# Returning four pairs of experts to their tokens by fp32 one-hot products instead of three by products in 16-bit parts, with the one-hot maps made earlier

## The chip, the core and the metric

One Trainium2 chip, one core, one launch. The metric is the device time of an execution in microseconds (us); lower is better. All times are of the whole kernel unless a stretch is named. Offsets such as "at 132.14" count from the start of the profiled span.

## What is computed

The reference is one transformer block with adaptive layer norm on 1024 tokens of width 256: normalised and modulated input, causal attention, a second normalisation, and a mixture of experts with a shared expert beside it. What matters here is the end of the mixture:

```
topk_idx, topk_w = _gate(x, gate_w, gate_bias)            # 4 of 32 experts for each of 1024 tokens
buf = zeros((E, CAP, H)).at[flat_e, slot].set(x_rep)      # at most CAP = 64 tokens for each expert
h   = silu(buf @ w1) * (buf @ w3);  ob = h @ w2           # per expert
y   = where(keep, ob[flat_e, slot], 0)                    # back to the tokens
out = (y.reshape(n, K, H) * topk_w).sum(1) + shared       # four contributions for each token
```

Each expert has a list of up to 64 tokens. Its 64 result rows have to come back to those tokens, be added up (up to four for a token) and be scaled by the token's factor.

## The kernel before

The 1024 tokens are NT = 8 tiles of 128; `base` holds the running output, one 128x256 tile for each i. The 32 experts are handled as 16 pairs (PAIRS), two experts of 64 slots on 128 partitions, and the pairs in 8 groups of two (EGROUPS). `slot_token[p, r]` says which token sits in slot p of pair r.

**Two ways back.** The result of pair r is a 128x256 fp32 tile, half of `ob[r // 2 % 4]`, written by VectorE in `expert_evac` (line 1178). For the first BACK = 13 pairs, GpSimd scatters it to rows of the DRAM tensor `results` by an indirect DMA (`give_back`, line 501). `results` has four rows for a token, one for each rank k of its four choices; after all scatters have landed (`wait_returned`, line 367) they are loaded back as `yin[i]`, first halves (ranks 0 and 1) by SP (line 421), second halves by ScalarE's queue (`load_rest`, line 765), eight tiles each. The last three pairs don't go through DRAM. TensorE multiplies a one-hot map (slot to token, 128x128 for each token tile) with their results and accumulates in PSUM (`return_first`, line 1693, for pair 13, and `return_last`, line 1700, for pairs 14 and 15). The maps are bf16, so each fp32 result is split into three bf16 parts: ScalarE casts (lines 761, 764, 772, 775), VectorE subtracts what the cast took (`first_rest_of`, `last_rest_of`, lines 1201 and 1208).

**The sum of the ranks.** For tiles 0, 1, 2, 4 and 6 VectorE adds the four ranks of `yin[i]` (`add_ranks`, line 1251; tile 0 partly by `add_rank`, line 1245) to `base`. For tiles 3, 5 and 7 TensorE adds them with identity products into the same PSUM bank (`add_ranks`, line 1707, four 128x256 fp32 matmuls a tile). VectorE then adds PSUM times the token's scale to `base` (`add_sums`, line 1264), and SP stores the tile (`store`, line 371).

**The order of the work** is written out by hand for each engine, and semaphores join them. TensorE: shared expert, then for each group `expert_up`, `turn_hid` of the group before, `turn_slots` of the next, `expert_down` of the group before (lines 1670 to 1691), then `shared_down(2)`, then the returns (lines 1717 to 1734). VectorE: `slot_index` (line 1045), two `shared_hid`, `shared_add(0)`, then the loop from line 1216, with the maps made inside it (`back_map`, line 1189, in groups 1 to 4; `back_map_first`, line 1196, in groups 5 and 6) and `score_sums` (line 1017, the scale of each token) in group 0; then the splitting and the final sums (lines 1235 to 1284). `slot_evac` (line 1157) turns a group's gathered inputs over to `expert_up`; TensorE waits for it (`slotT_dve`). GpSimd: 16 gathers (line 493) and 13 scatters in one queue.

Of the kernel before, what the change touches and what calls it, by code (L numbers as in the profile page):

```python
# [19 lines left out]
P = 128  # L20
ALU = mybir.AluOpType
# [3 lines left out]
BF16 = mybir.dt.bfloat16  # L25
# [14 lines left out]
def adaln_attention_moe(nc, x, qkv, o_proj, gamma, beta, gate_w, gate_bias, w1, w2, w3,  # L40
                        shared_gate, shared_up, shared_down, c, wmod, out):
    _, N, H = x.shape
# [11 lines left out]
    ROW = H + E  # L54
    BACK = PAIRS - 3
    assert (H, F, FS, CAP, KT, NT, E) == (256, 128, 256, 64, 2, 8, 32)
# [10 lines left out]
    with ExitStack() as ctx:  # L67
# [53 lines left out]
        def take(n):  # L121
# [25 lines left out]

        back = xin[:, 0:4, :].rearrange("p a b -> p (a b)").bitcast(BF16).rearrange("p (r t q) -> p r t q", r=2, t=NT)
        first_parts = xin[:, 4:6, :].rearrange("p a b -> p (a b)").bitcast(BF16)\
            .rearrange("p (m n) -> p m n", n=H)[:, 0:3]  # L150
        last_parts = h2T[:, 1, 0:768].bitcast(BF16).rearrange("p (m n) -> p m n", m=3)
        hot2 = xin[:, 4, 0:TB * E].bitcast(F16).rearrange("p (t e k) -> p t e k", t=TB, k=2)
# [7 lines left out]

        back_first = w13_sb[:, 16].rearrange("p w k f -> p (w k f)").bitcast(BF16).rearrange("p (t q) -> p t q", t=NT)
        first_back, last_back = ob[BACK // 2 % 4][:, H:2 * H], ob[3]
        yin = [w13_sb[:, 2 * i:2 * i + 2].rearrange("p e w k f -> p (e w k f)") for i in range(NT)]
# [135 lines left out]
        back_done = sem("back_done")  # L299
        back_first_done = sem("back_first_done")  # L300
        sum_mm = sem("sum_mm")
        down_mm = sem("down_mm")
        ob_done = sem("ob_done")
        first_parted = sem("first_parted")
        first_rest = sem("first_rest")
        last_parted = sem("last_parted")
        last_rest = sem("last_rest")
        final_done = sem("final_done")
# [23 lines left out]
        SHD_BANK = [bank[b] for b in (6, 2, 1, 0)]  # L332
        SHD_ORDER = [0, 1, 3, 2]
        SUM_ORDER = [0, 1, 2, 4, 6, 3, 5, 7]
        STORE_ORDER = [0, 1, 2, 4, 3, 6, 5, 7]
        ON_DVE = (0, 1, 2, 4, 6)
        SUM_BANK = [bank[b] for b in (2, 4, 3, 5, 7, 1, 6, 0)]
# [38 lines left out]
        def _(sp):  # L376
# [42 lines left out]
            wait_returned(sp)  # L419
            for i in range(NT):  # L420
                sp.dma_start(yin[i][:, 0:2 * H], results_rows[:, i, 0:2 * H]).then_inc(y_loaded[i], 16)
# [99 lines left out]
        def _(act):  # L521
# [228 lines left out]
            for g in range(EGROUPS):  # L750
# [5 lines left out]
                if g >= 2:  # L756
                    act.wait_ge(hid_done, g - 1)
                a.activation(act_h[:, g % 2], bank[4 + g % 2][:, :].rearrange("p (r w f) -> p r w f", r=2, w=2)[:, :, 0, :],
                             ACT.Silu).then_inc(silu_done, 1)
            act.wait_ge(ob_done, BACK + 1)  # L760
            a.copy(first_parts[:, 0], first_back).then_inc(first_parted, 1)
            hid_evac(EGROUPS - 1)
            act.wait_ge(first_rest, 1)
            a.copy(first_parts[:, 1], first_back).then_inc(first_parted, 1)
            def load_rest(first, end):
                for i in range(first, end):
                    act.dma_start(yin[i][:, 2 * H:], results_rows[:, i, 2 * H:]).then_inc(y_rest_loaded[i], 16)

            act.wait_ge(ob_done, PAIRS)
            wait_returned(act)  # L770
            load_rest(0, 1)
            a.copy(last_parts[:, 0], last_back).then_inc(last_parted, 1)
            load_rest(1, 3)
            act.wait_ge(last_rest, 1)
            a.copy(last_parts[:, 1], last_back).then_inc(last_parted, 1)
            load_rest(3, NT)

        @block.vector
        def _(dve):
# [370 lines left out]
            place_slots(2)  # L1150
            shared_hid(0, 1)
            slot_index()
            shared_hid(1, 0)
            shared_hid(1, 1)
            shared_add(0)

            def slot_evac(g):
                dve.wait_ge(slotT_mm, g + 1)
                v.tensor_scalar(slotT[:, 1, 256 * g:256 * g + 256], bank[1][:, 0:256],
                                modc[:, 0, 1:2], modc[:, 1, 1:2], ALU.mult, ALU.add).then_inc(slotT_dve, 1)  # L1160
# [27 lines left out]

            def back_map(i):

                for r in range(2):
                    last = v.tensor_scalar(back[:, r, i, :], count_f[:, :], float(P * i),
                                           slot_token[:, BACK + 1 + r:BACK + 2 + r], ALU.add, ALU.is_equal)
                last.then_inc(back_done, 1)

            def back_map_first(i):

                v.tensor_scalar(back_first[:, i, :], count_f[:, :], float(P * i),
                                slot_token[:, BACK:BACK + 1], ALU.add, ALU.is_equal).then_inc(back_first_done, 1)

            def first_rest_of(n):

                dve.wait_ge(first_parted, n)
                with nc.allow_low_precision("third of three 16-bit parts"):
                    v.tensor_tensor(first_back if n == 1 else first_parts[:, 2], first_back, first_parts[:, n - 1],
                                    ALU.subtract).then_inc(first_rest, 1)

            def last_rest_of(n):

                dve.wait_ge(last_parted, n)  # L1210
                with nc.allow_low_precision("third of three 16-bit parts"):
                    v.tensor_tensor(last_back if n == 1 else last_parts[:, 2], last_back, last_parts[:, n - 1],
                                    ALU.subtract).then_inc(last_rest, 1)

            slot_evac(0)
            for g in range(EGROUPS - 1):
                slot_evac(g + 1)
                if g == 0:
                    shared_add(1)
                expert_hid(g)  # L1220
                scores_of_slots(g)
                if g == 0:
                    score_sums()
                else:
                    expert_evac(g - 1)
                if 1 <= g < 5:
                    back_map(2 * g - 2)
                    back_map(2 * g - 1)
                elif g >= 5:
                    for i in range(4 * g - 20, 4 * g - 16):  # L1230
                        back_map_first(i)
            scores_of_slots(EGROUPS - 1)
            expert_evac(EGROUPS - 2)
            expert_hid(EGROUPS - 1)
            first_rest_of(1)
            first_rest_of(2)
            expert_evac(EGROUPS - 1)
            shared_add(3)
            last_rest_of(1)
            shared_add(2)  # L1240
            last_rest_of(2)
            dve.wait_ge(base_done, NB)
            dve.wait_ge(scale_done, 1)

# [42 lines left out]
        def _(pe):  # L1287
# [404 lines left out]

            def return_first(i):

                for m in range(3):
                    t.matmul(SUM_BANK[i][:, 0:H], back_first[:, i, :], first_parts[:, m], start=(m == 0), stop=False)

            def return_last(i):

                for r in range(2):  # L1700
                    for m in range(3):
                        last = t.matmul(SUM_BANK[i][:, 0:H], back[:, r, i, :], last_parts[:, m, H * r:H * r + H],
                                        start=False, stop=(i in ON_DVE and r == 1 and m == 2))
                if i in ON_DVE:
                    last.then_inc(sum_mm, 1)
# [10 lines left out]

            pe.wait_ge(back_first_done, NT)
            pe.wait_ge(back_done, NT)
            pe.wait_ge(first_rest, 2)
            pe.wait_ge(hidT_done, EGROUPS)  # L1720
            for i in (0, 1, 3, 2, 6):
                return_first(i)
            pe.wait_ge(ob_done, PAIRS)
            return_first(4)
            pe.wait_ge(last_rest, 2)
            for i in (0, 1, 2, 4, 3, 6):
                return_last(i)
            pe.wait_ge(base_done, NB)
            for i in (5, 7):
                return_first(i)  # L1730
                return_last(i)
            add_ranks(3)
            add_ranks(5)
# [27 lines left out]
```

## Time and profile before

| | us |
|---|---|
| median of 3 executions | 151.67 (150.92 to 152.44) |
| the profiled execution, its own time | 153.48 |
| the profiled execution, span from first to last instruction | 151.7 |

The rows further down are of the profiled execution, whose time is its span and 1.78 us around it. An entry such as "L1450" is a line of the kernel. A matmul on fp32 operands appears as two records in the trace, one on bf16 operands as one. Records of one engine overlap, so the time that a series takes is read from start to start.

### The profile page before, as it was taken

How to read it: one execution, taken by the hardware profiler on the slowest of the kernel's cores; microseconds unless marked ns; L12 is line 12 of the kernel's file. 1: busy time of each engine (PE TensorE's matmuls, PEld its weight loads, DVE VectorE, ACT ScalarE, POOL GpSimd, SP SyncE). 2: the span in 40 equal slices, each digit the busy share in tenths (PEclk: the TensorE clock that was granted, in tenths of full speed). 3: DMA queues.
4: the chain of work that ended last, by engine and by line, in shares of the span. 5: the costliest groups of instructions: out<-in, count | busy, mean ns of one | idle time of the engine just before them, and what ended most of it. 6: DMA issues, size and time to landing. Idle time of an engine off the chain costs nothing.

```text
span 151.7 us, 2802 instructions
## 1 busy us (share of the span) xinstructions
PE 143.6 (95%) x937; PEld 104.2 (69%) x937; DVE 112.2 (74%) x394; ACT 65.3 (43%) x173; POOL 48.6 (32%) x71
## 2 busy tenths in 40 slices
PE   7979999999999999999999999999999999999981
PEld 7946637648667667489888878855666656778750
DVE  2758889988998649679875992427778879575993
ACT  3125773378252542974995981032433332220000
POOL 7500000629913000000300005777777777200000
PEclk9999999999999999999999999999999999999998
DMA  4999999999999999700200301454434111289973
GB/s 109 284 345 377 421 422 387 359 348 348 348 351 349 349 348 349 244 8 0 79 0 0 121 0 43 113 114 125 103 93 100 48 62 55 65 251 339 397 285 104
DMA packets 22801, 31.28 MB, mean 206 GB/s; under 512 B 2146, under 2 KB 18056, under 8 KB 22787
## 3 DMA queue, kind: packets, MB, share of 16 engines
q1 hardware_dynamic: 20210, 25.62, 50.2%
q0 software_dynamic: 1424, 3.39, 8.3%
q10 hardware_dynamic: 1152, 2.10, 3.8%
q8 instruction: 7, 0.11, 0.3%
q14 instruction: 8, 0.06, 0.1%
HBM read 23.65 MB, written 8.13 MB: 209 GB/s over the span
## 4 chain that ended last, share of the span: by engine, by line
PE 59%; DVE 18%; DMA 9%; SPq 5%; issue 4%; ACT 2%; DVEq 0%; ACTq 0%
PE bank L1643 9%; PE bank L1450 7%; PE score_pair L1502 6%; DMA w_sb<-in_L_attn_o_proj_dram 5%; DMA w_sb<-results 5%; PE score_pair L1428 4%; PE score_pair L1424 4%; PE bank L1665 4%; PE bank L1300 4%; PE bank L1502 4%; PE score_pair L1300 3%; PE bank L1437 2%; PE score_pair L1627 2%; PE score_pair L1450 2%; PE score_pair L1656 2%
## 5 line engine op out<-in xcount | busy, mean ns | idle before, releaser
L496 POOL DMA_INDIRECT arena<-token_rows,gather_idx x16 | 16.0, 1003 | 10.4 <-DVE gather_idx L1050 5.8
L1643 PE MATMUL bank<-w_sb,arena 128*64 128x256 f32 x128 | 17.0, 387 | 0.0
L1450 PE MATMUL bank<-arena 128*128 128x256 f32 x56 | 13.7, 382 | 0.2 <-ACT arena L598 0.2
L469 POOL TENSOR_TENSOR base<-aT,mod 128x256 f32<-128x256 f32 x8 | 5.8, 724 | 24.2 <-DVE aT L861 20.4
L505 POOL DMA_INDIRECT results<-arena,res_idx x11 | 11.2, 1018 | 3.4 <-issue 2.7
L1643 PEld LDWEIGHTS bank<-w_sb,arena 128*64 128x64 f32 x128 | 8.4, 136 | 5.2 <-issue 2.1
L1450 PEld LDWEIGHTS bank<-arena 128*128 128x128 f32 x56 | 10.1, 190 | 2.3 <-issue 1.3
L589 ACT ACTIVATE prob<-score_pair,nmax 128x128 f32<-128x128 f32 (+7 forms) x8 | 5.9, 742 | 11.6 <-DVE nmax L934 11.5
L1428 PE MATMUL score_pair<-arena 128*128 128x512 f32 (+3 forms) x24 | 10.2, 504 | 0.0
L1424 PE MATMUL score_pair<-arena 128*128 128x512 f32 (+3 forms) x24 | 9.8, 490 | 0.0
L484 POOL DMA_INDIRECT first_row<-results,first_idx x1 | 1.2, 1242 | 23.6 <-DVE rows L960 23.6
L1665 PE MATMUL bank<-w_sb,prob 128*64 128x256 f32 x64 | 8.3, 381 | 0.0
L746 ACT COPY prob<-score_pair 128x256 f32<-128x256 f32 x8 | 3.0, 372 | 12.4 <-PE score_pair L1656 12.4
L1313 PE MATMUL score_pair<-ones_bf 128*128 128x98 bf16 x94 | 7.0, 266 | 1.1 <-POOL ones_bf L429 1.1
L625 ACT ACTIVATE h2T<-bank,modc 128x128 f32<-128x128 f32 x16 | 6.3, 449 | 3.9 <-PE bank L1458 3.9
L739 ACT ACTIVATE arena<-score_pair,modc 128x256 f32<-128x256 f32 x8 | 4.5, 563 | 7.4 <-PE score_pair L1627 7.0
L1300 PE MATMUL score_pair<-arena,w_sb 128*128 128x512 f32 x16 | 7.3, 597 | 0.3 <-issue 0.3
L1313 PEld LDWEIGHTS score_pair<-ones_bf 128*128 128x128 bf16 x94 | 6.9, 134 | 1.1 <-POOL ones_bf L429 1.1
L1300 PE MATMUL bank<-arena 128*128 128x256 f32 x32 | 7.5, 383 | 0.0
L933 DVE TENSOR_REDUCE bmax<-score_pair 128x1 f32<-128x128 f32 (+7 forms) x8 | 6.0, 751 | 1.7 <-PE score_pair L1428 1.7
L1300 PEld LDWEIGHTS bank<-arena 128*128 128x128 f32 x32 | 5.8, 190 | 0.7
L1300 PE MATMUL score_pair<-shd_sb,aT 128*128 128x256 f32 x24 | 6.3, 393 | 0.0
(223 smaller groups left out, 333.3 us busy)
## 6 DMA issues: line engine op xcount, KB each, us to landing
w_sb<-in_L_ffn_w_dram SPq DMA_DIRECT2D x12, 1024.0 KB, 12.0
results<-prob SPq DMA_DIRECT2D x1, 4096.0 KB, 16.1
w_sb<-results SPq DMA_DIRECT2D x8, 256.0 KB, 8.2
w_sb<-results ACTq DMA_DIRECT2D x8, 256.0 KB, 9.1
token_rows<-rows SPq DMA_DIRECT2D x8, 144.0 KB
xin<-in_L_attn_x_dram SPq DMA_DIRECT2D x4, 256.0 KB, 6.7
w_sb<-in_L_wmod_dram SPq DMA_DIRECT2D x1, 1024.0 KB, 10.6
out_dram<-base SPq DMA_DIRECT2D x8, 128.0 KB, 1.8
```

Of the source, the lines that this page charges most:

```text
L496: nc.gpsimd.indirect_dma_start(out=slot_in[:, r, :], out_offset=None, in_=rows_d, in_offset=bass.IndirectOffsetOnAxis(ap=gather_idx[:, r:r ...
L505: nc.gpsimd.indirect_dma_start(out=results_d, out_offset=bass.IndirectOffsetOnAxis(ap=res_idx[:, r:r + 1], axis=0), in_=ob[g % 4][:, (r % ...
L625: last = a.activation(h2T[:, k, P * i:P * i + P], ring_bank(f"x{i}")[:, P * k:P * k + P], ACT.Identity, bias=modc[:, 1, k:k + 1], scale=mo ...
L933: chain(v.tensor_reduce(bmax[:, i:i + 1], score_pair[i % 2][:, 0:n], AX_X, ALU.max))
L1300: last = t.matmul(dst, lhsT, rhs, start=(n == 0), stop=(n == len(terms) - 1))
L1313: t.matmul(bank[1][:, 0:98], ones_bf[:, :], ones_bf[:, 0:98], start=True, stop=True)
L1424: t.matmul(dst[:, 0:w], qT[:, 0, P * i:P * i + P], xnT[:, 0, 512 * b:512 * b + w], start=True, stop=False)
L1428: last = t.matmul(dst[:, 0:w], qT[:, 1, P * i:P * i + P], xnT[:, 1, 512 * b:512 * b + w], start=False, stop=True)
L1450: last = t.matmul(PV_BANK[i][:, 0:H], probT[:, i % 2, j, :], vo[:, j, :], start=(j == 0), stop=(j == i))
L1502: last = t.matmul(SH_BANK[key][:, 256 * c:256 * c + 256], w[:, k, P * ft:P * ft + P], h2T[:, k, 512 * half + 256 * c:512 * half + 256 * c ...
L1643: last = t.matmul(bank[4 + g % 2][CAP * side:CAP * side + CAP, 2 * F * r:2 * F * r + 2 * F], slotT[:, k, CAP * e:CAP * e + CAP], w13_sb[:, ...
L1665: last = t.matmul(bank[6 + g % 2][CAP * side:CAP * side + CAP, H * r:H * r + H], hidT[:, g % 2, r, CAP * side:CAP * side + CAP], w2_sb[:, ...
```

## The change

Pairs 12 to 15 come back by one-hot products (BACK = PAIRS - 4), and pairs 0 to 11 by scatters. Maps and results stay fp32, with no splitting: the ScalarE casts and VectorE subtractions go. All 32 maps (4 pairs by 8 tiles, fp32 in four homes that are free by then) are made by `back_map(n, first, end)`: 14 of them and `score_sums` ahead of the first `slot_evac` (where `score_sums` leaves the loop's group 0), six between the first and the second `slot_evac`, four in group 0, and eight in groups 1 to 3. TensorE returns the tiles after `shared_down(2)` in the order 0, 1, 2, 4, 6, 3, 5, 7, with four fp32 matmuls for each, and adds the ranks of 3, 5 and 7 as before. ScalarE issues its loads as soon as the scatters have landed, where it waited for the last results before.

```
-    BACK = PAIRS - 3
+    BACK = PAIRS - 4
...
+        back = [home.rearrange("p (t q) -> p t q", t=NT)
+                for home in (xin_flat[:, 0:N], xin_flat[:, N:2 * N], h2T[:, 1, :], rows_flat[:, 0:N])]
...
-            act.wait_ge(ob_done, BACK + 1)
-            a.copy(first_parts[:, 0], first_back).then_inc(first_parted, 1)
             hid_evac(EGROUPS - 1)
-            act.wait_ge(first_rest, 1)
-            a.copy(first_parts[:, 1], first_back).then_inc(first_parted, 1)
...
-            act.wait_ge(ob_done, PAIRS)
             wait_returned(act)
-            load_rest(0, 1)
-            a.copy(last_parts[:, 0], last_back).then_inc(last_parted, 1)
-            load_rest(1, 3)
-            act.wait_ge(last_rest, 1)
-            a.copy(last_parts[:, 1], last_back).then_inc(last_parted, 1)
-            load_rest(3, NT)
+            for i in Y_ORDER:
+                act.dma_start(yin[i][:, 2 * H:], results_rows[:, i, 2 * H:]).then_inc(y_rest_loaded[i], 16)
...
+            def back_map(n, first, end):
+                for i in range(first, end):
+                    v.tensor_scalar(back[n][:, i, :], count_f[:, :], float(P * i),
+                                    slot_token[:, BACK + n:BACK + n + 1], ALU.add, ALU.is_equal).then_inc(back_done, 1)
             slot_index()
+            dve.wait_ge(slot_done, 1)
+            back_map(0, 0, 4)
+            score_sums()
             shared_hid(1, 0)
+            back_map(0, 4, 8)
             shared_hid(1, 1)
+            dve.wait_ge(scale_done, 1)
+            back_map(1, 0, 4)
             shared_add(0)
+            back_map(1, 4, 6)
...
             slot_evac(0)
+            back_map(1, 6, 8)
+            back_map(2, 0, 4)
             for g in range(EGROUPS - 1):
                 slot_evac(g + 1)
                 if g == 0:
+                    back_map(2, 4, 8)
                     shared_add(1)
                 expert_hid(g)
                 scores_of_slots(g)
-                if g == 0:
-                    score_sums()
-                else:
+                if g >= 1:
                     expert_evac(g - 1)
-                if 1 <= g < 5:
-                    back_map(2 * g - 2)
-                    back_map(2 * g - 1)
-                elif g >= 5:
-                    for i in range(4 * g - 20, 4 * g - 16):
-                        back_map_first(i)
+                if g == 1:
+                    dve.wait_ge(rows_stored, 16 * (NT + 1))
+                    back_map(3, 0, 2)
+                elif g == 2:
+                    back_map(3, 2, 5)
+                elif g == 3:
+                    back_map(3, 5, 8)
...
             expert_hid(EGROUPS - 1)
-            first_rest_of(1)
-            first_rest_of(2)
             expert_evac(EGROUPS - 1)
             shared_add(3)
-            last_rest_of(1)
             shared_add(2)
-            last_rest_of(2)
...
+            def return_slots(i):
+                for r in range(BACK, PAIRS):
+                    last = t.matmul(SUM_BANK[i][:, 0:H], back[r - BACK][:, i, :],
+                                    ob[r // 2 % 4][:, H * (r % 2):H * (r % 2) + H],
+                                    start=(r == BACK), stop=(i not in ON_PE and r == PAIRS - 1))
...
+            pe.wait_ge(back_done, NT * (PAIRS - BACK))
             pe.wait_ge(hidT_done, EGROUPS)
-            for i in (0, 1, 3, 2, 6):
-                return_first(i)
             pe.wait_ge(ob_done, PAIRS)
-            return_first(4)
-            pe.wait_ge(last_rest, 2)
-            for i in (0, 1, 2, 4, 3, 6):
-                return_last(i)
+            return_slots(0)
+            return_slots(1)
+            return_slots(2)
+            return_slots(4)
+            return_slots(6)
+            return_slots(3)
+            add_ranks(3)
             pe.wait_ge(base_done, NB)
-            for i in (5, 7):
-                return_first(i)
-                return_last(i)
-            add_ranks(3)
+            return_slots(5)
+            return_slots(7)
             add_ranks(5)
             add_ranks(7)
```

## Rows read from the trace of the kernel before

**Rows 1.** The page: the chain that ended last, shares of the span by engine.

```profile
PE 59%; DVE 18%; DMA 9%; SPq 5%; issue 4%; ACT 2%; DVEq 0%; ACTq 0%
```

**Rows 2.** Chain of waits, the end: start us, us, engine, tile, line.

```profile
131.23 0.89 DVE aT L1185 x2
132.14 0.34 ACTq L767
132.53 7.00 DMA w_sb<-results
139.63 0.70 DVE w_sb L1259
...
149.03 0.39 DVE base L1267
```

**Rows 3.** Timeline from 128 on: start, us, engine line op tiles xcount [idle before].

```profile
131.11 2.00 PE L1300 MATMUL score_pair<-shd_sb,aT 128*128 128x256 f32 x8
...
132.94 0.49 PE L1696 MATMUL score_pair<-xin,w_sb 128*128 128x256 bf16 x3
...
137.27 2.13 PE L1702 MATMUL bank<-h2T,xin 128*128 128x256 bf16 x18
...
137.92 0.43 DVE L1255 TENSOR_TENSOR w_sb<-w_sb 128x256 f32<-128x256 f32 x1 [1.77 <-DMA w_sb<-results]
...
145.20 3.16 PE L1713 MATMUL score_pair<-w_sb,ident 128*128 128x256 f32 x12 [0.66 <-DMA w_sb<-results]
...
148.56 0.87 DVE L1267 SCALAR_TENSOR_TENSOR base<-score_pair,scale,base 128x256 f32<-128x256 f32 x2
```

**Rows 4.** Timeline: GpSimd's last two scatters, and SP's loads of the results.

```profile
127.53 0.99 POOL L505 DMA_INDIRECT results<-arena,res_idx  x1 [0.30 <-issue]
...
128.82 1.17 POOL L505 DMA_INDIRECT results<-arena,res_idx  x1 [0.30 <-issue]
...
131.57 4.97 SPq L421 DMA_DIRECT2D w_sb<-results  x8
```

**Rows 5.** Chain of waits, attention: a back-to-back run of fp32 matmuls.

```profile
73.13 3.45 PE score_pair L1450 x16
```

**Rows 6.** Groups by line, 132 to 150: xcount, busy us, mean ns, idle before.

```profile
L1713 PE MATMUL score_pair<-w_sb,ident 128*128 128x256 f32 x16 | 4.2, 392 | 0.7 <-DMA w_sb<-results 0.7
...
L1713 PE MATMUL bank<-w_sb,ident 128*128 128x256 f32 x8 | 2.2, 393 | 0.3 <-DMA w_sb<-results 0.3
```

**Rows 7.** Timeline of VectorE and TensorE, 94 to 104, around the first group.

```profile
94.65 0.69 DVE L1062 TENSOR_TENSOR aT<-prob,bank 128x512 f32<-128x512 f32 x1 [2.31 <-PE bank L1502]
...
96.11 1.89 PE L1300 MATMUL bank<-shd_sb,aT 128*128 128x256 f32 x8
...
96.38 0.69 DVE L1062 TENSOR_TENSOR aT<-prob,score_pair 128x512 f32<-128x512 f32 x1 [1.04 <-PE score_pair L1502]
...
98.03 0.69 DVE L1067 TENSOR_TENSOR base<-bank,base 128x512 f32<-128x512 f32 x1 [0.97 <-PE bank L1300]
...
98.64 0.53 DVE L1159 TENSOR_SCALAR arena<-score_pair,modc 128x256 f32<-128x256 f32 x1
...
99.32 1.08 PE L1643 MATMUL bank<-w_sb,arena 128*64 128x256 f32 x8
...
103.10 0.69 DVE L1067 TENSOR_TENSOR base<-score_pair,base 128x512 f32<-128x512 f32 x1 [1.53 <-PE score_pair L1300]
```

**Rows 8.** Timeline of VectorE: score_sums from first to last, and four maps.

```profile
104.42 0.43 DVE L1020 TENSOR_TENSOR xin<-mask_bf,rows 128x256 f32<-128x256 bf16 x1
...
105.54 0.20 DVE L1023 RECIPROCAL scale<-ssum 128x8 f32<-128x8 f32 x1
...
108.12 0.87 DVE L1192 TENSOR_SCALAR xin<-count_f,slot_token 128x128 bf16<-128x128 f32 x4
```

**Rows 9.** Lines 903 and 847: ns min/median/max, first and last start us.

```profile
L903 DVE TENSOR_SCALAR mod<-mod x2: 284/285/286, 21.9 to 46.3; 128x256 f32<-128x256 f32 x2
L847 DVE TENSOR_SCALAR aT<-xin,rstd,nmr x2: 406/410/414, 7.4 to 7.7; 128x256 f32<-128x256 f32 x2
```

More of the change, by code:

```diff
@@ L146, in adaln_attention_moe @@
         hidT = prob[:, 1, 0:512].rearrange("p (b r s) -> p b r s", b=2, r=2)
[L148 to L151, printed above, removed]
+        xin_flat, rows_flat = xin[:, :, :].rearrange("p i h -> p (i h)"), rows[:, :, :].rearrange("p i c -> p (i c)")
+        back = [home.rearrange("p (t q) -> p t q", t=NT)
+                for home in (xin_flat[:, 0:N], xin_flat[:, N:2 * N], h2T[:, 1, :], rows_flat[:, 0:N])]
         hot2 = xin[:, 4, 0:TB * E].bitcast(F16).rearrange("p (t e k) -> p t e k", t=TB, k=2)
@@ L159, in adaln_attention_moe @@
         hotx = xin[:, 7, 0:TB * TOPK * E // 2].bitcast(F16).rearrange("p (t e k) -> p t e k", t=TB, k=TOPK)
-        back_first = w13_sb[:, 16].rearrange("p w k f -> p (w k f)").bitcast(BF16).rearrange("p (t q) -> p t q", t=NT)
-        first_back, last_back = ob[BACK // 2 % 4][:, H:2 * H], ob[3]
         yin = [w13_sb[:, 2 * i:2 * i + 2].rearrange("p e w k f -> p (e w k f)") for i in range(NT)]
@@ L299, in adaln_attention_moe @@
         back_done = sem("back_done")
-        back_first_done = sem("back_first_done")
         sum_mm = sem("sum_mm")
@@ L303, in adaln_attention_moe @@
         ob_done = sem("ob_done")
[L304 to L307, printed above, removed]
         final_done = sem("final_done")
@@ L333, in adaln_attention_moe @@
         SHD_ORDER = [0, 1, 3, 2]
+        Y_ORDER = [0, 1, 2, 3, 4, 5, 6, 7]
         SUM_ORDER = [0, 1, 2, 4, 6, 3, 5, 7]
         STORE_ORDER = [0, 1, 2, 4, 3, 6, 5, 7]
-        ON_DVE = (0, 1, 2, 4, 6)
+        ON_PE = (3, 5, 7)
         SUM_BANK = [bank[b] for b in (2, 4, 3, 5, 7, 1, 6, 0)]
@@ L419, in _ @@
             wait_returned(sp)
-            for i in range(NT):
+            for i in Y_ORDER:
                 sp.dma_start(yin[i][:, 0:2 * H], results_rows[:, i, 0:2 * H]).then_inc(y_loaded[i], 16)
@@ L759, in _ @@
                              ACT.Silu).then_inc(silu_done, 1)
-            act.wait_ge(ob_done, BACK + 1)
-            a.copy(first_parts[:, 0], first_back).then_inc(first_parted, 1)
             hid_evac(EGROUPS - 1)
-            act.wait_ge(first_rest, 1)
-            a.copy(first_parts[:, 1], first_back).then_inc(first_parted, 1)
-            def load_rest(first, end):
-                for i in range(first, end):
-                    act.dma_start(yin[i][:, 2 * H:], results_rows[:, i, 2 * H:]).then_inc(y_rest_loaded[i], 16)
-            act.wait_ge(ob_done, PAIRS)
-            wait_returned(act)
-            load_rest(0, 1)
-            a.copy(last_parts[:, 0], last_back).then_inc(last_parted, 1)
-            load_rest(1, 3)
-            act.wait_ge(last_rest, 1)
-            a.copy(last_parts[:, 1], last_back).then_inc(last_parted, 1)
-            load_rest(3, NT)
+            wait_returned(act)
+            for i in Y_ORDER:
+                act.dma_start(yin[i][:, 2 * H:], results_rows[:, i, 2 * H:]).then_inc(y_rest_loaded[i], 16)
         @block.vector
@@ L1187, in expert_evac @@
                                            op0=ALU.mult, op1=ALU.mult).then_inc(ob_done, 1)
[L1189 to L1213, printed above, removed]
             slot_evac(0)
+            back_map(1, 6, 8)
+            back_map(2, 0, 4)
             for g in range(EGROUPS - 1):
@@ L1234, in _ @@
             expert_hid(EGROUPS - 1)
-            first_rest_of(1)
-            first_rest_of(2)
             expert_evac(EGROUPS - 1)
             shared_add(3)
-            last_rest_of(1)
             shared_add(2)
-            last_rest_of(2)
             dve.wait_ge(base_done, NB)
-            dve.wait_ge(scale_done, 1)
             def add_rank(i, k):
@@ L1691, in _ @@
             shared_down(2)
[L1693 to L1704, printed above, removed]
+            def return_slots(i):
+                for r in range(BACK, PAIRS):
+                    last = t.matmul(SUM_BANK[i][:, 0:H], back[r - BACK][:, i, :], ob[r // 2 % 4][:, H * (r % 2):H * (r % 2) + H],
+                                    start=(r == BACK), stop=(i not in ON_PE and r == PAIRS - 1))
+                if i not in ON_PE:
                     last.then_inc(sum_mm, 1)
@@ L1715, in add_ranks @@
                 last.then_inc(sum_mm, 1)
-            pe.wait_ge(back_first_done, NT)
-            pe.wait_ge(back_done, NT)
-            pe.wait_ge(first_rest, 2)
+            pe.wait_ge(back_done, NT * (PAIRS - BACK))
+            pe.wait_ge(hid_done, EGROUPS)
             pe.wait_ge(hidT_done, EGROUPS)
-            for i in (0, 1, 3, 2, 6):
-                return_first(i)
             pe.wait_ge(ob_done, PAIRS)
-            return_first(4)
-            pe.wait_ge(last_rest, 2)
-            for i in (0, 1, 2, 4, 3, 6):
-                return_last(i)
+            return_slots(0)
[5 more added lines that the diff above has]
+            add_ranks(3)
             pe.wait_ge(base_done, NB)
-            for i in (5, 7):
-                return_first(i)
-                return_last(i)
-            add_ranks(3)
+            return_slots(5)
+            return_slots(7)
             add_ranks(5)
```

## The prediction

> **What bounds the kernel now.** I read the page first, and there the chain that ended last: it lies on TensorE for 59% of the span, but VectorE holds 18% and transfers 9%, so the stages have different limits [rows 1]. The chain's end says which stage the change touches. VectorE writes the last results (L1185) from 131.23; ScalarE's queue issues its first load of scattered results at 132.14; the chain then sits 7.00 us in loads, and from 139.63 it runs through VectorE's sums to the last one at 149.03 [rows 2]. So the tail, some 20 us, is bounded by loads and then VectorE. TensorE has slack there: its last rank products, from 145.20, waited 0.66 us for loads, and were over at 148.36 (145.20 and 3.16) while VectorE was still at its own tiles and did the last two sums at 148.56 [rows 3]. I then read the timeline for what starts these loads: GpSimd's scatters run one behind the other, 1.29 us from start to start, the last at 128.82, and SP's loads start at 131.57, 1.58 after its end at 129.99 [rows 4]. The reader is to see a tail of three strands (loads, VectorE, TensorE) of which TensorE is the one with room, and how much room it has decides the case.
>
> **TensorE's returns.** The old ones are 9 bf16 matmuls a tile, 72 in all. Eighteen of them took 2.13 us with 0.27 for the last to run out, so one follows another after 0.109 us [rows 3], and 72 cost 7.9 us. The new ones are 4 fp32 matmuls a tile, 32 in all, of the same 128x256 shape. An fp32 matmul is two records: the rank products of three tiles, 12 matmuls, are 16 and 8 records [rows 6]. Sixteen such records take 3.45 us in attention, 0.216 each [rows 5], and eight give the same when the last record's 0.38 is left out, (1.89 - 0.38) / 7 [rows 6, 7]. So a new matmul costs 0.431 us, four times an old one, and 32 cost 64 x 0.2157 = 13.8 us. Fewer than half as many matmuls, but 5.9 us more of TensorE. The rank products stay at 24 x 0.2157 = 5.2 us.
>
> **Where they start.** The fp32 splitting that held back the old returns of pairs 14 and 15 is gone, but the new ones all wait for the last results, which VectorE has finished at 132.12 (131.23 and 0.89) [rows 2], and stand behind `shared_down(2)`, whose eight records start at 131.11 and let the next in at 131.11 + 8 x 0.2157 = 132.84 [rows 3]. The old ones started at 132.94 [rows 3]: nothing is won here. Old, 13.1 us of work were spread over 132.94 to 148.36, 15.4 us, with waits for the splitting and the loads. New, 64 + 24 = 88 records run without a gap: 132.84 + 18.98 = 151.82. I look for a wait among them and find none that counts: ranks are wanted after 48 records (tile 3, 143.2), after 72 (tile 5, 148.4) and 80 (tile 7, 150.1). Old, the 12 records from 145.20 were the last of the 24, so tile 3's had been issued before, and all were over at 148.36 [rows 3]; the loads now start earlier.
>
> **From there to the end.** VectorE's sum starts 0.2 us after the last record has been let through (eight records from 96.11 give 97.83, VectorE starts at 98.03) [rows 7]: 152.02, and one sum is 0.48, to 152.50. Old, the last two sums ended at 148.56 + 0.87 = 149.43 [rows 3], and the span 2.27 us later; that is the store, and stays. 152.50 + 2.27 = 154.77, or +3.07.
>
> **VectorE and ScalarE in the tail.** They lose casts and subtractions, and the loads start earlier. One scatter less takes away 1.29 us and the 0.18 by which the last one was longer than the one before it [rows 4], so loads would start at about 130.1, SP's 1.5 and ScalarE's 2.0 us earlier. VectorE waited for the first tile's second half until 137.92 and then had work to 149.43, 11.5 us [rows 3]; from 135.9 on it would be done at 147.4. All of it now lies beside TensorE's 19 us, so I cost it at nothing. It is what comes next if TensorE were faster (first rival).
>
> **Ahead of the experts.** VectorE has holes of 2.31, 1.04 and 0.97 us before the three steps that wait for the shared expert [rows 7]. Four maps take 0.87 us, 0.20 from start to start; score_sums lasts from 104.42 to 105.74, 1.32 us [rows 8]. Four maps and score_sums are 2.19 and fit the first hole, four maps fit each of the others. The two maps behind `shared_add(0)` don't: `slot_evac(0)` starts right behind it at 98.64 and ends at 99.17, and TensorE's `expert_up(0)` starts 0.15 later, at 99.32 [rows 7]. Two maps push both by 0.40. This is not taken up later: the next hole on TensorE's way is where VectorE waits 1.53 us for TensorE itself, until 103.10 [rows 7], and that shifts along. The next six maps, 1.3 us, lie in VectorE's hole before the second `slot_evac`, and the eight in the loop replace 24. Bounds: nothing if `expert_up(0)` is really released by something else, 0.9 if each of the 14 maps counts with a full 0.28 instead of 0.20 (0.13 + 0.08 + 0.15 of overflow, and 0.56). I take 0.40, the value of rows 8, whose operation differs only in the type written.
>
> On these maps the Trainium skill bears (VectorE: DVE Perf Modes, "The perf-mode tier table"): an fp32 `tensor_scalar` with both sides in SBUF runs at twice the elements per cycle. The trace agrees for constants, 0.285 us for 256 elements at L903, but not where the scalars are read per partition, 0.410 at L847 [rows 9]; a map has one scalar of each kind. By the rule, an estimate from these two rows, a map is 0.06 shorter, two cost 0.28 and the sum falls by 0.12; by L847 it stays.
>
> **The sum.** 3.07 + 0.40 = 3.47 us on the profiled execution: a span of 155.2, its own time 153.48 + 3.47 = 157.0. That execution lies 1.8 above the median of the runs, and the added work is TensorE's, which doesn't depend on it, so I put the difference on the median: 151.67 + 3.47 = 155.1 us, 2.3% slower.
>
> **Rivals.**
> 1. *The tail stays with loads and VectorE, and gains: faster.* If the returns fit beside VectorE's sums, the earlier loads decide: VectorE ends at 147.4 instead of 149.43 and the time is 151.67 - 2.0 = 149.7. For it: the chain's end lies on these two now [rows 2], and both get a start 1.5 to 2 us earlier. Against: TensorE must be through by about 146.9, so 44 matmuls in the 13.7 us from 133.2, under 0.31 us each; every fp32 row of this shape says 0.43 [rows 5 to 7]. 6%.
> 2. *Part of both: no change that can be told.* A measurement of this kernel tells about 1%, 1.5 us, from no change (its three runs span as much). To stay below 153.2 my sum would have to be 1.9 too large: an fp32 pace of 0.39 with a one-hot weight, or the 0.40 gone and 1.5 more. Nothing in the rows gives it. 8%.
> 3. *Slower by more.* The old tail waits 7.00 us for loads [rows 2], the new one doesn't. If the profiled execution's 1.8 us over the median were slow loads, the usual old tail is shorter and the new one is not: up to 5.3 more than before, 156.9. And 14 maps at their upper bound give 155.6. 12%.
> 4. *The scatters don't end earlier.* GpSimd's queue may refill the gap with longer steps. Then the loads come as they did, and since tile 3's ranks are wanted late the forecast stays. It is in the likeliest case.
>
> **Chances and range.** The forecast 74%, rival 1 6%, rival 2 8%, rival 3 12%. Faster by over 1% is rival 1, 0.06; within 1% rival 2, 0.08; slower the rest, 0.86. The range leaves out rival 1 and most of rival 2 and takes in rival 3 and the bounds: at the low end no cost of the maps, 154.7, less the 0.7 by which a run lies below the median, and some of rival 2, so 153.4; at the high end 156.9.
>
> **What would show it.** Right: 64 records of about 0.38 us and 0.216 apart at `return_slots`, TensorE busy without a gap from about 133.2 to 152.2, VectorE idle before its last two sums and waiting there for TensorE; loads issued near 130.1 on both queues and all landed before they are wanted; `expert_up(0)` at about 99.7. Wrong: two records closer than 0.216, returns that start before 132.8, VectorE busy to the end, or TensorE waiting for loads.

## The result, and the profile after

The changed kernel takes 156.51 us (median of 10, 156.25 to 156.97), the kernel before 152.01 in the same series (median of 10, 150.92 to 152.70). The ratio is 1.0308 with a 95% interval of 1.0281 to 1.0336: 4.5 us slower. The profiled execution of the changed kernel has a span of 155.3 us, 3.6 more than the 151.7 of the one before; its own time is 157.03.

The page of the changed kernel, TensorE's line and the chain that ended last by engine, against [rows 1]:

```profile
PE 148.7 (96%) x929; PEld 109.4 (70%) x929; DVE 111.9 (72%) x398; ACT 63.5 (41%) x169; POOL 47.5 (31%) x70
...
PE 70%; DVE 13%; DMA 5%; SPq 5%; issue 3%; ACT 2%; DVEq 0%
```

TensorE's share of the chain rose from 59 to 70%, and the shares of VectorE and of transfers fell from 18 to 13 and from 9 to 5. Where the old chain ended in 7.00 us of loads and then VectorE [rows 2], the new one stays on TensorE up to the last sum. The chain of waits of the changed kernel, its end (start, us, engine, tile, line; L1264 is the shared expert, L1660 the returns, L1671 the rank products):

```profile
131.71 1.92 PE score_pair L1264 x8
133.63 1.73 PE score_pair L1660 x8
135.36 1.73 PE bank L1660 x8
137.09 1.73 PE score_pair L1660 x8
138.81 5.18 PE bank L1660 x24
143.99 1.73 PE bank L1671 x8
145.72 3.45 PE score_pair L1660 x16
149.17 3.47 PE score_pair L1671 x16
152.66 0.48 DVE base L1231
```

Every group of eight records takes 1.73 us, 0.216 for each, and each group starts where the one before it lets it in. The 64 records of L1660 and the 24 of L1671 are the whole tail. The timeline of the same stretch shows the two strands that were late before [rows 3, 4] (SPq and ACTq are the issues on SP's and on ScalarE's queue):

```profile
130.21 3.82 SPq L414 DMA_DIRECT2D w_sb<-results  x8
130.22 3.97 ACTq L756 DMA_DIRECT2D w_sb<-results  x8
...
133.47 1.03 PE L1660 MATMUL score_pair<-arena,xin 128*128 128x256 f32 x4
...
135.44 0.43 DVE L1219 TENSOR_TENSOR w_sb<-w_sb 128x256 f32<-128x256 f32 x1
...
145.76 0.48 DVE L1231 SCALAR_TENSOR_TENSOR base<-bank,scale,base 128x256 f32<-128x256 f32 x1 [2.57 <-PE bank L1671]
...
150.94 0.48 DVE L1231 SCALAR_TENSOR_TENSOR base<-score_pair,scale,base 128x256 f32<-128x256 f32 x1 [2.60 <-PE score_pair L1671]
152.66 0.48 DVE L1231 SCALAR_TENSOR_TENSOR base<-score_pair,scale,base 128x256 f32<-128x256 f32 x1 [1.24 <-PE score_pair L1671]
```

Both queues now load from 130.2. VectorE takes up the first tile's second half at 135.44 without a wait, where it had waited until 137.92 [rows 3]. Then it waits three times for TensorE, 6.4 us in all: the earlier loads are there and buy nothing.

### The profile page after: what moved, and what is told of

Read it like the earlier page. It is cut to its first block, busy times and chain, and to the rows that moved or that the text cites. A ratio compares the mean times of both kernels' runs of the same rounds, so it can differ in the third digit from the quotient of the medians.

```text
span 155.3 us, 2785 instructions
## 1 busy us (share of the span) xinstructions
PE 148.7 (96%) x929; PEld 109.4 (70%) x929; DVE 111.9 (72%) x398; ACT 63.5 (41%) x169; POOL 47.5 (31%) x70
## 4 chain that ended last, share of the span: by engine, by line
PE 70%; DVE 13%; DMA 5%; SPq 5%; issue 3%; ACT 2%; DVEq 0%
PE bank L1607 9%; PE bank L1414 7%; PE score_pair L1466 6%; DMA w_sb<-in_L_attn_o_proj_dram 5%; PE score_pair L1660 4%; PE bank L1660 4%; PE score_pair L1392 4%; PE score_pair L1388 4%; PE bank L1629 4%; PE bank L1264 4%; PE bank L1466 4%; PE score_pair L1264 3%; PE bank L1401 2%; PE score_pair L1671 2%; PE score_pair L1414 2%
## 5 line engine op out<-in xcount | busy, mean ns | idle before, releaser
L498 POOL DMA_INDIRECT results<-arena,res_idx x10 | 10.0, 997 | 3.1 <-issue 2.1
L1264 PE MATMUL score_pair<-arena,w_sb 128*128 128x512 f32 x16 | 7.3, 597 | 0.3 <-issue 0.3
L1264 PE MATMUL bank<-arena 128*128 128x256 f32 x32 | 7.5, 382 | 0.0
L1167 DVE TENSOR_TENSOR h2T<-h2T,bank 128x256 f32<-128x256 f32 x8 | 3.4, 420 | 5.7 <-ACT h2T L751 5.7
L1264 PEld LDWEIGHTS bank<-arena 128*128 128x128 f32 x32 | 5.8, 190 | 0.7
```

The source lines that it names most:

```text
L498: nc.gpsimd.indirect_dma_start(out=results_d, out_offset=bass.IndirectOffsetOnAxis(ap=res_idx[:, r:r + 1], axis=0), in_=ob[g % 4][:, (r % ...
L1264: last = t.matmul(dst, lhsT, rhs, start=(n == 0), stop=(n == len(terms) - 1))
```

## The experiments

Ratios of the experiments are to the kernel before, run on the same chip in the same series.

### The two maps ahead of the first group

```
             shared_add(0)
-            back_map(1, 4, 6)
...
             slot_evac(0)
-            back_map(1, 6, 8)
+            back_map(1, 4, 8)
```

> The two maps of back_map(1, 4, 6) move behind the first slot_evac; nothing else changes. Theory A (TensorE's work alone sets the time from the first expert group to the end, so what delays that group is paid in full): TensorE's 0.41 us wait for slot_evac at the first expert_up goes and the time falls by 0.4 us, 155.3 to 154.9 in the span. Rival B (the wait is taken up in a later gap): no change, the last sum stays where it is to 0.1 us.

First the place in the changed kernel, timeline (L1135 are the maps, L1152 is `slot_evac(0)`):

```profile
98.18 0.69 DVE L1047 TENSOR_TENSOR base<-bank,base 128x512 f32<-128x512 f32 x1 [0.18 <-PE bank L1264]
...
98.78 0.47 DVE L1135 TENSOR_SCALAR xin<-count_f,slot_token 128x128 f32<-128x128 f32 x2
...
99.86 1.08 PE L1607 MATMUL bank<-w_sb,arena 128*64 128x256 f32 x8 [0.41 <-DVE arena L1152]
```

Then with the maps behind, timeline:

```profile
98.33 0.69 DVE L1047 TENSOR_TENSOR base<-bank,base 128x512 f32<-128x512 f32 x1 [0.18 <-PE bank L1263]
...
98.94 0.53 DVE L1151 TENSOR_SCALAR arena<-score_pair,modc 128x256 f32<-128x256 f32 x1
...
99.62 1.08 PE L1606 MATMUL bank<-w_sb,arena 128*64 128x256 f32 x8
```

From `shared_add(0)` to the first `expert_up` it is 99.86 - 98.18 = 1.68 us with the maps between them and 99.62 - 98.33 = 1.29 with them behind, the 1.29 of the kernel before (99.32 - 98.03 [rows 7]). So the two maps cost 0.39 us there, and TensorE's wait of 0.41 is gone. The time is 156.33, ratio 1.0268 (1.0219 to 1.0317): on the side of theory A, but the interval overlaps that of the changed kernel, so that it reaches the end in full isn't settled by the time. In the two profiles it does: the last sum stands at 152.43 against 152.66, and the stretch ahead of the maps is 0.15 us later here (98.33 against 98.18), so from there to the last sum it is 0.38 us less.

### Four rank products less

```
-        ON_PE = (3, 5, 7)
+        ON_PE = (5, 7)
...
             return_slots(3)
-            add_ranks(3)
...
+            add_ranks(3)
             add_sums(3)
```

The first of the two lines is TensorE's, the second VectorE's.

> Tile 3's four rank products go from TensorE to VectorE. Theory A: 8 records of 0.216 us less on TensorE, and VectorE has the 1.6 us in its waits: the time falls by 1.7. Rival C (VectorE and loads set the end): it rises by up to 1.6.

155.00 us, ratio 1.0188 (1.0132 to 1.0244), against 1.0308: 1.2% of 152, 1.8 us (1.5 by the medians), for 8 records of 0.216, which are 1.73. VectorE, with 1.6 us more to do, still ended in a wait for TensorE. Theory A holds, and rival C, by which the time would have risen, falls.

### Three pairs in place of four

```
-    BACK = PAIRS - 4
+    BACK = PAIRS - 3
...
-                if g == 1:
-                    dve.wait_ge(rows_stored, 16 * (NT + 1))
-                    back_map(3, 0, 2)
...
```

> The changed kernel with BACK = PAIRS - 3: three pairs by fp32 products, the fourth scattered again, all else as changed. Theory A: 16 records less on TensorE, 3.45 us, and the loads 1.3 us later don't matter: the time falls by 3.3 to 3.5, to about 153.1, near the kernel before. Rival C (the fourth pair is bought for earlier loads, which are worth something): it falls by 2 or less.

153.47 us, ratio 1.0089 (1.0052 to 1.0126): 2.2% or 3.3 us under the changed kernel (3.0 by the medians), for 16 records, 3.45 us. The fourth pair alone is thus two thirds to three quarters of the loss. The chain of waits of this kernel, its end:

```profile
134.71 7.09 DMA w_sb<-results
141.84 1.99 PE bank L1664 x8
143.84 2.59 PE score_pair L1653 x12
146.43 3.47 PE score_pair L1664 x16
```

Here the loads are back on the chain: TensorE's rank products (L1664) waited for tile 3's half. In this profile the loads started late, at 133.39; if it is typical, three fp32 pairs are about where TensorE and the loads meet.

### One bf16 part, without and with TensorE kept busy

```
-        back = [home.rearrange("p (t q) -> p t q", t=NT)
+        back = [home.bitcast(BF16)[:, 0:N].rearrange("p (t q) -> p t q", t=NT)
...
+                    dst = ob[g % 4].bitcast(BF16) if 2 * g >= BACK else ob[g % 4]
...
```

> The results of pairs 12 to 15 and their maps are written as bf16, so that a return is one bf16 matmul: this leaves out all that a bf16 loses, and is no version to use. TensorE's returns fall from 64 x 0.216 = 13.8 to 32 x 0.109 = 3.5 us. Theory A: TensorE leaves the end; VectorE, which had 6.4 us of waits in the tail, runs through and ends at about 146.7, so the span falls by about 6.0 to 149.3. Rival C (loads and VectorE set the end already, the matmuls lie beside them): under 1 us.

The median of four is 152.51. The one execution with a mean granted clock of 1.0 took 149.26 us, 7.2 us under the changed kernel's median; the other three, with clocks of 0.977 to 0.989, took 151.98 to 154.10, still 2.4 us or more under it. So rival C, with under 1 us, falls, and theory A's 6.0 lies between these. Timeline of one of the three, then its stretches of 1 us (us, busy time of PE, PEld, DVE, ACT, POOL, granted clock, DMA share, GB/s):

```profile
139.58 2.61 PE L1672 MATMUL bank<-w_sb,ident 128*128 128x256 f32 x8 [4.13 <-DMA w_sb<-results]
```

```profile
139.00:140.00 1.00, 0.42 (x2) 0.39 (x3) 0.96 (x3) 0.00 (x0) 0.00 (x0) 1.00 1.07 410
140.00:141.00 1.00, 1.00 (x6) 0.90 (x5) 0.93 (x3) 0.00 (x0) 0.00 (x0) 0.91 1.06 387
141.00:142.00 1.00, 1.00 (x4) 0.55 (x4) 1.00 (x2) 0.00 (x0) 0.00 (x0) 0.50 1.04 392
...
144.00:145.00 1.00, 1.00 (x5) 0.83 (x5) 0.97 (x2) 0.00 (x0) 0.00 (x0) 0.88 0.63 219
```

With its returns done early, TensorE stood 4.13 us in tile 3's rank products, waiting for loads. When it went on, the granted clock fell to 0.50, its level of 1.2 GHz, for some 3 us. The next run filled that wait with throw-away matmuls:

```
             return_slots(3)
+            pe.wait_ge(base_done, NB)
+            for _ in range(80):
+                t.matmul(SUM_BANK[5][:, 0:P], ones_bf[:, :], ones_bf[:, :], start=True, stop=True)
             add_ranks(3)
```

> e2_one_part (the same precision left out) with 80 throw-away bf16 matmuls between the last return and tile 3's rank products, where TensorE had waited 4.13 us before its granted clock fell to half. Theory G (the fall of the clock behind that wait is what made three of four executions of e2 slow): clock 1.0 in all executions, time 149.3 to 150.3, and no spread of 5 us. Rival (the loads vary by themselves): the spread of 149 to 154 stays.

The clock was 1.0 in seven of eight executions and 0.998 in the other: with the wait filled it doesn't fall. The time didn't follow: 152.37 (150.87 to 153.43), ratio 1.0020 (0.9975 to 1.0064). Theory G is right on the clock and wrong on the time: at a full clock the executions still differ by 2.6 us, and none reaches 149.26. The throw-away matmuls hold tile 3's rank products until 140.39, so they may cost something themselves; no run tells. What bounds the kernel then is in its timeline, where VectorE runs with one wait of 0.83 us from 134.23 to 146.84, and TensorE's last rank products wait for loads:

```profile
145.26 1.99 PE L1672 MATMUL score_pair<-w_sb,ident 128*128 128x256 f32 x8 [0.32 <-DMA w_sb<-results]
...
147.29 0.48 DVE L1232 SCALAR_TENSOR_TENSOR base<-score_pair,scale,base 128x256 f32<-128x256 f32 x1 [0.46 <-PE score_pair L1672]
```

So with ten microseconds of TensorE's returns taken away, this kernel is level with the kernel before, at the next limit: loads and VectorE.

### The kernel before, once more

> The kernel before, profiled once more. Its profiled execution had a span of 151.7 where nine others had 149.6 to 151.1. Theory D (its loads were slow, as the third rival had it): this profile has a span of about 150.0, the same TensorE work up to 131, and the first second-half load waited for (137.9 then) lands 1 to 1.7 us earlier. Rival E (the difference lies ahead of the experts): the first expert group starts 1 us or more earlier than 99.3 and the tail is as long as it was.

The span is 150.3 us, the first `expert_up` starts at 99.39 (99.32 in [rows 7]): rival E falls. Timeline of this profile, which has the same lines as [rows 3, 4]:

```profile
132.23 3.85 SPq L421 DMA_DIRECT2D w_sb<-results  x8
132.27 0.34 ACTq L767 DMA_DIRECT2D w_sb<-results  x1
...
136.58 0.42 DVE L1255 TENSOR_TENSOR w_sb<-w_sb 128x256 f32<-128x256 f32 x1
...
145.64 1.99 PE L1713 MATMUL score_pair<-w_sb,ident 128*128 128x256 f32 x8 [0.63 <-DMA w_sb<-results]
...
147.67 0.48 DVE L1267 SCALAR_TENSOR_TENSOR base<-score_pair,scale,base 128x256 f32<-128x256 f32 x1 [0.45 <-PE score_pair L1713]
```

VectorE takes the first tile's second half at 136.58 instead of 137.92, 1.34 us earlier and without a wait, and its last sum ends at 148.15 instead of 149.43. Theory D holds, and the row adds something: SP's loads started 0.66 us later than in the first profile (132.23 against 131.57 [rows 4]) and the half landed earlier all the same. Two things differ: SP's lead over ScalarE's queue, 0.04 us here and 0.57 there, and the time from GpSimd's last scatter (128.88 here) to SP's loads, 3.35 us here and 2.75 there. In this execution the tail ends on loads and TensorE: its last rank products wait 0.63 us for tile 7's ranks, and VectorE's last sum waits for them.

### One scatter less in the old tail

```
-                engine.wait_ge(returned[b], 16 * sum(r // 2 % 4 == b for r in range(BACK)))
+                engine.wait_ge(returned[b], 16 * sum(r // 2 % 4 == b for r in range(BACK - 1)))
...
-                for r in range(2 * g, min(2 * g + 2, BACK)):
+                for r in range(2 * g, min(2 * g + 2, BACK - 1)):
```

> The kernel before with pair 12 neither scattered nor returned: this leaves its contribution out. One part of the change by itself, in the old tail: one scatter less, loads of SP 1.3 us earlier, ScalarE's loads still behind the last results. Theory F (the old tail hangs on loads, so a scatter less is worth something there, and the change has paid for it where it can no longer be cashed): 0.5 to 1.3 us faster than before. Rival (VectorE's sums alone bind): no change within 0.3.

153.45 us, ratio 1.0094 (1.0057 to 1.0130): slower, which neither theory F nor its rival had. Timeline:

```profile
129.86 5.77 SPq L421 DMA_DIRECT2D w_sb<-results  x8
...
132.03 0.34 ACTq L767 DMA_DIRECT2D w_sb<-results  x1
...
138.92 0.42 DVE L1255 TENSOR_TENSOR w_sb<-w_sb 128x256 f32<-128x256 f32 x1 [2.88 <-DMA w_sb<-results]
```

SP's loads are 1.7 us earlier than in [rows 4], ScalarE's are where they were, and VectorE gets the first tile's second half a full microsecond later, at 138.92. From this came theory H: what SP has issued ahead is served before the half that VectorE needs first. It was tried from both sides, with SP made to wait for the last results as ScalarE does:

```
             wait_returned(sp)
+            sp.wait_ge(ob_done, PAIRS)
```

> The kernel before, with SP's loads also behind the last results, so that both queues start together at about 132.1; SP's start is up to 0.6 us later, nothing is earlier. Theory H (first halves of later tiles that SP has issued ahead are served before the first tile's second half, for which VectorE waits, so SP's lead over ScalarE's queue is what costs): not slower than the kernel before, and no wait of VectorE above 0.3 us for the first tile's second half. Rival (an earlier load is a gain on either queue): slower by about 0.5 us.

> e7_before_12_scatters (pair 12's contribution left out) with SP's loads behind the last results too: its lead over ScalarE's queue falls from 2.17 us to nothing. Theory H: the 0.9% that e7 lost come back, 151.8 to 152.2 us, with no wait of VectorE for the first tile's second half. Rival: as slow as e7, 153.4, or slower.

The kernel before with this wait: 152.41, ratio 1.0013 (0.9980 to 1.0046), no change; VectorE doesn't wait for the first tile's second half. Its profile tests little: both queues start there at 133.0, behind the scatters, when the last results had been written by 132.58, so the added wait held nothing back. The twelve-scatter kernel with it: 152.16, ratio 0.9996 (0.9965 to 1.0028), against 1.0094: SP's loads start 2.35 us later and the time falls by 1.0%. Its timeline:

```profile
132.16 0.36 ACTq L768 DMA_DIRECT2D w_sb<-results  x1
132.21 3.90 SPq L422 DMA_DIRECT2D w_sb<-results  x8
...
137.08 0.42 DVE L1256 TENSOR_TENSOR w_sb<-w_sb 128x256 f32<-128x256 f32 x1
```

Theory H's forecast comes true on both, and on the twelve-scatter kernel that is a test. But the added wait changes two things, SP's lead and how early its loads start, and loads are slow without any lead too. Timeline of the kernel with four rank products less, where both queues start together:

```profile
130.08 5.39 SPq L414 DMA_DIRECT2D w_sb<-results  x8
130.09 5.77 ACTq L756 DMA_DIRECT2D w_sb<-results  x8
...
137.72 0.69 DVE L1223 TENSOR_TENSOR w_sb<-w_sb 128x512 f32<-128x512 f32 x1 [0.94 <-DMA w_sb<-results]
```

SP's eight issues take 5.39 us, where they take 3.82 in the changed kernel, and VectorE waits for tile 1. They take 5.82 to 5.98 in three more profiles in which the queues start together: the two with one bf16 part, and the one with GpSimd adding ranks (further down). The three profiles with a lead (0.57 and 2.17 us, and 2.40 with ScalarE's loads late, further down) have 4.97 to 5.77, all others at most 4.36. All seven slow ones start SP's loads 2.4 to 2.8 us after GpSimd's last scatter began; of those that start as soon only two are quick, and the five that start 3.3 us or more after it are all quick. So a lead isn't needed for slow loads. With a lead it is the first tile's second half that comes late, in three of three; whether the lead or the early start costs the time isn't separated by these runs.

### The load order by tile

```
-            for i in range(NT):
+            for i in (0, 1, 2, 4):
                 sp.dma_start(yin[i][:, 0:2 * H], results_rows[:, i, 0:2 * H]).then_inc(y_loaded[i], 16)
+                sp.dma_start(yin[i][:, 2 * H:], results_rows[:, i, 2 * H:]).then_inc(y_rest_loaded[i], 16)
...
-                for i in range(first, end):
+                for i, half in [(i, half) for i in (3, 5, 6, 7) for half in range(2)][first:end]:
...
```

> The kernel before, with SP loading both halves of tiles 0, 1, 2, 4 in this order and ScalarE's queue both halves of 3, 5, 6, 7. Theory H: VectorE's tiles land in the order in which it adds them, it has no wait behind 135.2 and ends at about 147; what is left is TensorE's wait for tile 7's ranks: 0.3 to 1.0 us faster than the kernel before. Rival: ScalarE's queue, which starts later and has the casts between its loads, brings 5 to 7 later than before: slower.

155.84 us, ratio 1.0235 (1.0195 to 1.0275). Timeline:

```profile
140.61 0.69 DVE L1262 TENSOR_TENSOR w_sb<-w_sb 128x512 f32<-128x512 f32 x1 [1.68 <-DMA w_sb<-results]
...
146.58 0.69 DVE L1262 TENSOR_TENSOR w_sb<-w_sb 128x512 f32<-128x512 f32 x1 [1.01 <-DMA w_sb<-results]
```

VectorE waits for tile 1 until 140.61 and for tile 4 until 146.58, about 3 us for each tile. Each queue now brings a tile by itself; before, the two halves of a tile came on two queues side by side. Theory H made a wrong forecast here, and the rival is right on the time but not on the tiles: VectorE waits for SP's. The DMA engines moved 363 to 390 GB/s in each stretch of 1 us from 141 to 146; a tile's 512 KB in 3 us are about 175, an estimate, so SP's queue got about half, and VectorE's tiles came at that pace. That the two halves of a tile have to travel together is a reading of this; no run tests it by itself.

### ScalarE's loads late in the changed kernel

```
+            act.wait_ge(ob_done, PAIRS)
             wait_returned(act)
```

> The changed kernel, with ScalarE's loads behind the last results again, 2 us later (SP leads by 2 us, as in e7). Theory A (TensorE's work sets the tail and the loads have slack): no change within 0.2 us, 156.3 to 156.7, though VectorE now waits for the first tile's second half. Rival C (the loads' time still counts): slower by 1 us or more.

157.27 us, ratio 1.0344 (1.0290 to 1.0397), above the forecast's 156.7; the interval holds the changed kernel's 1.0308, so the 0.2 us can't be told, and rival C's 1 us isn't excluded by the time. The timeline says more:

```profile
138.87 0.43 DVE L1220 TENSOR_TENSOR w_sb<-w_sb 128x256 f32<-128x256 f32 x1 [4.24 <-DMA w_sb<-results]
...
151.89 0.48 DVE L1232 SCALAR_TENSOR_TENSOR base<-score_pair,scale,base 128x256 f32<-128x256 f32 x1 [1.24 <-PE score_pair L1672]
```

VectorE stands 4.24 us for the half and still ends by waiting 1.24 us for TensorE, as in the changed kernel; the span is 154.5.

### GpSimd for the ranks

```
-        ON_PE = (3, 5, 7)
+        ON_PE = ()
+        POOLED = (3, 5, 7, 6)
...
+            for n, i in enumerate(POOLED):
+                g.tensor_tensor(yin[i][:, 0:2 * H], yin[i][:, 0:2 * H], yin[i][:, 2 * H:4 * H], ALU.add)
+                g.tensor_tensor(yin[i][:, 0:H], yin[i][:, 0:H], yin[i][:, H:2 * H], ALU.add)
...
```

> The changed kernel with the two maps behind slot_evac(0) and with the ranks of tiles 3, 5, 7 and 6 added by GpSimd, which is idle in the tail, so that TensorE has the 32 returns alone and VectorE one sum of ranks less; loads in the order 0, 3, 1, 5, 2, 7, 4, 6. Theory A: TensorE's tail is 24 records, 5.2 us, shorter; its last product is let through at about 146.8 and VectorE's last sum ends at 147.5 to 148.5: a span of 150.0 to 150.8, level with the kernel before. Rival (GpSimd and VectorE hold each other up when both add in SBUF): additions on VectorE over 0.8 us or on GpSimd over 2 us, and a span above 152.

156.52 us, ratio 1.0308 (1.0248 to 1.0369): no gain on the changed kernel. Timeline:

```profile
138.59 1.22 POOL L521 TENSOR_TENSOR w_sb<-w_sb 128x256 f32<-128x256 f32 x1
...
141.30 0.79 POOL L521 TENSOR_TENSOR w_sb<-w_sb 128x256 f32<-128x256 f32 x1
141.54 0.48 DVE L1240 SCALAR_TENSOR_TENSOR base<-bank,scale,base 128x256 f32<-128x256 f32 x1
...
142.63 1.27 POOL L518 TENSOR_TENSOR w_sb<-w_sb 128x512 f32<-128x512 f32 x1 [0.54 <-DMA w_sb<-results]
142.67 1.51 DVE L1233 TENSOR_TENSOR w_sb<-w_sb 128x256 f32<-128x256 f32 x1
...
145.87 0.59 PE L1678 MATMUL score_pair<-aT,rows 128*128 128x256 f32 x2
...
151.69 0.87 DVE L1240 SCALAR_TENSOR_TENSOR base<-score_pair,scale,base 128x256 f32<-128x256 f32 x2
```

TensorE is through at about 146.4, as theory A had it, and the gain is taken up, mostly as the rival had it: VectorE's addition, 0.424 us in the changed kernel, lasts 0.83 or 1.51 beside GpSimd's, and VectorE ends at 152.56. Over all its operations the stretching adds up to 4.0 us; a wait of 1.78 us for tile 1's loads, until 138.54, comes on top. It is operations with both operands in SBUF that stretch, though not each time (L1232 kept its 0.69 at 138.54, and GpSimd's addition beside it took 1.22); L1240, with one operand in PSUM, keeps its 0.48 while GpSimd adds. The Trainium skill (VectorE: DVE Perf Modes, "Two Vector instructions with no wait between them") says that an instruction with two SBUF tensors reads the second through an interface shared with GpSimd; the rows of 0.83 and 1.51 us agree.

No version tried is faster than the kernel before.

## Why the prediction was right, and where it was off

The forecast was 155.1, the kernel takes 156.51. Its steps in order:

- **The pace of the returns** was right: 0.216 us a record, 88 of them without a gap, TensorE busy in the whole tail. Removing 8 or 16 records gave 1.8 and 3.3 us back by the ratios, 1.5 and 3.0 by the medians, where their paces make 1.73 and 3.45.
- **Their start** was put at 132.84 plus the 0.40 of the maps, 133.24; the row says 133.47: the stretch ahead of the maps is 0.15 us later (98.18 against 98.03), and the returns start 1.83 us behind `shared_down(2)` (131.64), as the old ones did, and not 1.73. From `shared_down(2)` to the returns nothing was won, as said.
- **The maps ahead of the experts** cost 0.39 where 0.40 was written, and score_sums and the other maps fitted the holes. Of the Trainium skill's rule for fp32 `tensor_scalar`, which the prediction cites, the trace now shows the new map itself: a median of 0.278 us or 0.280, the same as the bf16 map's 0.278 and not 0.06 less. With a scalar read per partition the rule gives no gain here, and the sum without it was the right one.
- **VectorE and the loads** came as said: loads at 130.2, no wait for them, and three waits for TensorE of 6.4 us.
- **The span** was forecast at 155.2 and is 155.3.
- **The step that was off is the last one**, "I put the difference on the median". 3.47 us were worked out on the profiled execution, and 3.6 were found between the two profiled ones; but the medians lie 4.5 apart. The execution profiled before was late in its loads: 137.92 against 136.58 in the second profile, and its span 151.7 against 150.3. The new tail doesn't contain this wait, so the 1.3 us should have been added. Two smaller terms nearly cancel: the median before is 152.01 over ten executions where three gave 151.67, and the execution profiled after lies 0.5 above its median. The late loads were the third rival, at 12%, and it belonged in the sum at least in part: the execution's own time, 1.8 above the median, pointed to it.
- **The first rival** is priced too high. Its price, 2.0 us, was worked out on the same late execution; with TensorE out of the way and its clock held, the one-part kernel was level with the kernel before (1.0020), not 1.3% faster; only one execution, without the throw-away matmuls, was as fast as that (149.26).
- **The fourth rival** can't be told from the forecast by the time, as it said; the scatters did end earlier.

## What to carry to other kernels

Fewer matmuls aren't less TensorE: four fp32 matmuls cost 1.73 us where nine bf16 ones cost 0.98, and an engine with slack in a tail has exactly as much as the stage's rows show, here some 2 us (15.4 of stretch, 13.1 of work), where the change asked for 6. A difference worked out on one profiled execution carries over to the median only for the terms that both kernels share; a wait that one of them doesn't have must be read from a typical execution. And before an engine is relieved, price what binds next: with TensorE freed, this tail fell back on loads and VectorE and was no faster than before.

## What the runs showed of the hardware that had not been expected

- **Where one queue led, the other's first load came late.** Where SP's queue was 2.17 us ahead of ScalarE's, the first load of ScalarE's was used 6.89 us after its issue (132.03 to 138.92); with 0.57 us, 5.78; with 0.04 us, 4.31 at most, without a wait. Starting loads earlier on one queue alone made the kernel 0.9% slower, and holding them back undid it. That the lead is the cause isn't shown: in four profiles loads were slow (5.39 to 5.98 us for SP's eight issues, against 3.82) with both queues starting together.
- **TensorE's clock falls behind a wait in the tail.** After 4.13 us of waiting the granted clock was 0.50 in the stretches from 141 to 144, with TensorE at work again since 139.58; with throw-away matmuls in the wait it stayed at 1.0.
- **GpSimd's and VectorE's additions in SBUF can stretch each other**: 0.42 to as much as 1.51 us on VectorE, 0.79 to 1.22 on GpSimd.
